# Grouped attention's last four steps: scores made one step ahead in two PSUM banks, the low part of the attended values taken first on VectorE

## The chip, the core and the metric

The kernel runs on one core of a Trainium2 chip. The metric is the device time of one execution in microseconds (us). The engines are TensorE (PE, its weight loads are PEld), VectorE (DVE), ScalarE (ACT), GpSimd (POOL) and SyncE (SP), which issues the DMAs. Each has its own in-order queue of instructions; they wait for one another on semaphores.

## The reference, cut to what matters

The model has four layers, each an attention and a feed-forward part, over x of 8 x 128 tokens and 512 channels in float32. The change is in the attention of the second layer, and one line pair in the mixture of experts behind it:

```python
q = (query @ Wq).reshape(nb, q_len, 32, 128); k, v = ...  # 8 key/value heads
q = q * cos + _rotate_half(q) * sin
k = k * cos + _rotate_half(k) * sin
scores = where(mask == 0, -1e9, q @ k.T / sqrt(128))      # per batch row and head
attn = softmax(scores, axis=-1)
x = (attn @ v) @ Wo                                       # added to the residual
...
moe_out = sum over the 2 chosen of 3 experts of act(h @ w1 + b1) @ w2 + b2
```

## The kernel before

`grouped_attention` goes over G = 8 groups of R = 4 query heads that share one key/value head, and in each group over NB = 8 steps, one for each batch row b of 128 tokens. Step b of group g (number t = 8g + b) does the following:

- TensorE: scores of four heads (line 1017, 128x128 each, bank S_BANK = 3); then the projection of a later half group; the first half (heads 0, 1) of the output product of the step before (`output`, `split_product`, lines 45 to 47); in the last group's steps 4 to 7, where no projection is left, the transposes of rows of the next stage's normalised x (`m.turn_row`, line 151, rows 0 and 1 in step 4, 2 and 3 in step 5, 4 in step 6, 5 in step 7), and in step 7 the first chunk of the mixture's first product; the transposes of the probabilities (line 151, a_prob); the second half of the output; the product of probabilities and values (line 1042, bank OT_BANK).
- VectorE: mask over the scores (line 1178), maximum (1181), bias (1185); in the last group normalised rows of x (`normalise`, line 145); the low part of the attended values of the step before (`o_low`, line 57: the whole minus its fp32r rounding); reciprocal and product that finish the softmax (1196, 1198); then low parts of the transposed rows (`x_low`, line 57), and the residual add (1164) of the step before with its row statistics (122, 123).
- ScalarE: four exponentials (1085), copies of transposed rows (1337), the copy of the transposed probabilities (1097), sums of absolute values of rows (1344), the rounding of the attended values (1102, the high part), and in steps 5 and 6 the rounding of expert weights (1353).
- GpSimd: 1/sqrt(variance) of each row (128, 129), and low parts of the first expert weights in two pieces behind rows 5, 6 and 7 (`low_chunks`, line 57).
- SyncE: the loads; the first three expert matrices are loaded once the last values are made.

The output product needs both parts of the attended values of the step before, so TensorE waits for `o_low` (`low_ready`). It needs the probabilities for their transposes (`prob_ready`). The order within each engine is written out by hand. Steps 4 to 7 of the last group stand behind the loop over groups, as straight code (`group(G - 1, last=True)`). Values of v are projected into V_BANK = 2, which nothing uses once the last copy of v is made. `Mixture.first_product` puts its chunks in turn into banks 2 and 3 (PRE_BANK + u % 2).

Of the kernel before, what the change touches and what calls it, by code (L numbers as in the profile page):

```python
# [11 lines left out]
ACT = mybir.ActivationFunctionType  # L12
AX = mybir.AxisListType

P = 128
NB = 8
# [802 lines left out]
def grouped_attention(k, dram, a, tiles, m):  # L819
# [20 lines left out]
    fill, gate, one, negmax, bias, total, inv = (tiles[n] for n in (  # L840
        "fill", "gate", "one", "negmax", "bias", "total", "inv"))
    TURNED_IN = {4: (0, 1), 5: (2, 3), 6: (4,), 7: (5,)}
    S = {n: k.sem("a1_" + n) for n in (
        "qk_ready",
        "turned", "rotated", "v_ready", "v_copied", "s_ready", "bias_ready", "exp_ready", "prob_ready",
# [112 lines left out]
    @block.tensor  # L958
    def _(pe):
        def unit(g, half, h):  # L960

            project(g, half, [-1, 0] if h == 0 else [h])
            values(g, 4 * half + h)

        def project(g, half, heads):
            for j in heads:
                r = 10 * g + rotation(half, j)
                bank = QK_BANK + rotation(half, j) % 2
                if half == 0 and j < 0:
                    pe.wait_ge(wk_loaded, 16 * (g + 1))  # L970
                elif half == 0:
                    pe.wait_ge(S["split"], 2 * (2 * R * g + j + 1))
                after_first(pe, S["turned"], r - 1)
                for c in range(C):
                    tok = slice(half * HALF, (half + 1) * HALF)
                    if j < 0:
                        last = nc.tensor.matmul(ps[:, bank, :], wk[:, c, :], k.ctxT[:, c, tok],  # L977
                                                start=c == 0, stop=c == C - 1)
                    else:
                        last = split_product(nc, ps[:, bank, :], parts(wq, j, c), parts(xT, c, tok),  # L980
                                             c == 0, c == C - 1)
                last.then_inc(S["qk_ready"], 1)

        def values(g, b):
            after_first(pe, S["v_copied"], 8 * g + b)
            for c in range(C):
                last = nc.tensor.matmul(ps[:, V_BANK, 0:HD], k.ctxT[:, c, b * P:(b + 1) * P], wv[:, g, c, :],  # L987
                                        start=c == 0, stop=c == C - 1)
            last.then_inc(S["v_ready"], 1)

        def output(g, b, heads):

            t = 8 * g + b
            if heads[0] == 0:
                output_waits(g, b)
            for h in heads:
                last = split_product(nc, ps[:, Y_BANK + b % 2, :],
                                     [oT[:, b % 2, part, h * P:(h + 1) * P] for part in (HI, LO)],
                                     parts(wo, g % 2, h), h == 0, h == R - 1)
            if heads[-1] == R - 1:  # L1000
                last.then_inc(S["y_ready"], 1)

        def output_waits(g, b):
            t = 8 * g + b
            if b == 0:
                pe.wait_ge(S["split"], 4 * R * (g + 1))
            pe.wait_ge(S["low_ready"], NB + t + 1)
            after_first(pe, S["y_added"], t - 1)

        def step(g, b, project):  # L1010
            t = 8 * g + b
            turned_rows = () if project else TURNED_IN.get(b, ())
            if b % 4 == 0:
                pe.wait_ge(S["rotated"], 10 * g + 5 * (b // 4 + 1))
            after_first(pe, S["exp_ready"], R * t)
            for h in range(R):
                last = nc.tensor.matmul(ps[:, S_BANK, h * P:(h + 1) * P], qT[:, h, b * P:(b + 1) * P],  # L1017
                                        kT[:, b * P:(b + 1) * P], start=True, stop=True)
            last.then_inc(S["s_ready"], 1)
            if b < 4:  # L1020
                unit(g, 1, b)
            elif project:
                unit(g + 1, 0, b - 4)
            if before(g, b):
                output(*before(g, b), (0, 1))
            for row in turned_rows:
                if row == 0:
                    pe.wait_ge(S["turned"], 10 * G)
                m.turn_row(pe, row)
            if not project and b == NB - 1:  # L1030
                pe.wait_ge(S["v_copied"], G * NB)
                m.first_product(pe, 0, [0])
            pe.wait_ge(S["prob_ready"], t + 1)
            after_first(pe, S["pt_copied"], t)
            k.transpose4(PT_BANK, prob[:, b % 2, :, :].rearrange("p h k -> p (h k)")).then_inc(S["pt_ready"], 1)
            if before(g, b):
                output(*before(g, b), (2, 3))
            pe.wait_ge(S["pt_copied"], t + 1)
            pe.wait_ge(S["v_copied"], t + 1)
            if before(g, b):  # L1040
                pe.wait_ge(S["low_ready"], NB + t)
            nc.tensor.matmul(ps[:, OT_BANK, :], v[:, b, :], probT[:, b % 2, :], start=True, stop=True)\  # L1042
              .then_inc(S["ot_ready"], 1)


        k.arrived(pe, "a1_wv")
        k.arrived(pe, "ctxT_again")
        project(0, 0, [-1])
        for b in range(NB):
            pe.wait_ge(k.xn_ready, NB * 2 + b + 1)  # L1050
            after_first(pe, S["low_ready"], b - 1)
            k.transpose4(4 + b % 2, k.xn[:, b % 2, :]).then_inc(k.xt_ready, 1)
            if b == 4:
                pe.wait_ge(S["low_ready"], 4)
            if b >= 4:
                project(0, 0, [b - 4])
                values(0, b - 4)
        pe.wait_ge(S["low_ready"], NB)

        def group(g, last=False):  # L1060
            for b in range(NB):
                step(g, b, not last)

        group(0)
        with pe.Fori(1, G - 1) as g:
            group(g)
        group(G - 1, last=True)
        m.first_product(pe, 0, [1])
        output(G - 1, NB - 1, range(R))
        pe.wait_ge(S["y_added"], G * NB - 1)  # L1070

    @block.scalar
    def _(act):
# [5 lines left out]
        def step(g, b, project):  # L1079
            t = 8 * g + b  # L1080
            slot = b % 2
            act.wait_ge(S["bias_ready"], t + 1)
            after_first(act, S["pt_ready"], t - 1)
            for h in range(R):
                nc.scalar.activation(prob[:, slot, h, :], ps[:, S_BANK, h * P:(h + 1) * P], ACT.Exp,  # L1085
                                     bias=bias[:, slot, h:h + 1], scale=scale,
                                     accum_out=total[:, slot, h:h + 1]).then_inc(S["exp_ready"], 1)
            if b < 4:
# [37 lines left out]
    def _(dve):  # L1126
# [43 lines left out]
        def step(g, b, project, last):  # L1170
            t = 8 * g + b
            own = own0 + OWN * t
            slot = b % 2
            scores = ps[:, S_BANK, :].rearrange("p (h k) -> p h k", h=R)

            dve.wait_ge(S["s_ready"], t + 1)
            nc.vector.memset(gate[:, :], 0.0)
            nc.vector.copy_predicated(scores, hidden[:, b, :].unsqueeze(1).to_broadcast([P, R, P]),  # L1178
# [8 lines left out]
            next_g, half, h = (g, 1, b) if b < 4 else (g + 1, 0, b - 4)  # L1187
            if h == 0 and (project or b < 4):
                turn(next_g, half, -1)
            if last and b in TURNED_IN:  # L1190
                for row in TURNED_IN[b]:
                    m.normalise(dve, row)
            if before(g, b):
                o_low(*before(g, b))
            dve.wait_ge(S["exp_ready"], R * (t + 1))
            nc.vector.reciprocal(inv[:, slot, :], total[:, slot, :]).then_inc(k.dve_own, 1)
# [41 lines left out]
class Mixture:  # L1238
# [80 lines left out]
    def first_product(self, pe, n, chunks=range(C)):  # L1319

        e, half, S = n // 2, n % 2, self.S
        pe.wait_ge(S["w_low"], 2 * e + 1)
        pe.wait_ge(S["xt_low"], 4 * half + 4)
        for f in chunks:
            u = C * n + f
            after_first(pe, S["act_ready"], u - 1)
            for c in range(C):
                last = split_product(self.k.nc, self.k.ps[:, self.PRE_BANK + u % 2, :],
                                     parts(self.w[2 * e % self.SLOTS], c, slice(f * P, (f + 1) * P)),
                                     parts(self.xT, c, slice(half * self.HALF, (half + 1) * self.HALF)),  # L1330
                                     c == 0, c == C - 1)
            last.then_inc(S["pre_ready"], 1)
# [42 lines left out]
def mixture_of_experts(k, ctx, dram, m, table, ahead):  # L1375
# [91 lines left out]
    def _(act):  # L1467
        def activations(n, f):

            e, u = n // 2, C * n + f  # L1470
            act.wait_ge(S["pre_ready"], u + 1)
            after_first(act, S["act_low"], u - C + 1)
            nc.scalar.activation(act_whole[:, f, :], ps[:, PRE_BANK + u % 2, :], FUNCS[e],
                                 bias=b1[:, e, f:f + 1]).then_inc(S["act_ready"], 1)
            if f == 0:
                after_first(act, S["out_ready"], 4 * (n - 1))
            act.wait_ge(S["act_ready"], u + 1)
            nc.scalar.copy(act_T[:, n % 2, HI, f, :], act_whole[:, f, :]).then_inc(S["act_high"], 1)
# [1104 lines left out]
```

## Time and profile before

| | us |
|---|---|
| median of 3 runs | 1280.83 |
| lowest, highest | 1279.87, 1281.56 |
| profiled execution | 1281.14 |
| its span, first to last instruction | 1279.3 |
| step 4 of the last group starts its line 1042 product of step 3 at | 818.05 |
| end of the stretch in question | 866.78 |

Times inside the span are in us from its start. The engines' busy times overlap. A row of a timeline gives start, duration, engine, source line, what is written and read, how often, and in brackets how long the engine was idle before and what ended that. Durations overlap where an instruction starts before the one ahead has ended.

### The profile page before, as it was taken

The page shows a single profiled execution, that of the slowest core. Times are in us where ns is not written, and L with a number is a line of the kernel's source. Part 1 is how long each engine was busy: PE and PEld are TensorE (multiplying, and loading weights), DVE is VectorE, ACT ScalarE, POOL GpSimd, SP SyncE. Part 2 cuts the span into 40 slices and gives each one's busy share as a digit, 9 for nine tenths or more (in the row PEclk, how much of TensorE's full clock was granted, in tenths as well). Part 3 has the DMA queues.
Part 4 walks back from the last instruction along what each step waited for, and adds up shares of the span by engine and source line. Part 5 has one row for each costly group of instructions (what it writes and reads, how often), then busy time and mean ns, then how long its engine had stood idle before and what let it go on. Part 6 is the DMA issues. An engine that isn't in the chain of part 4 may idle for free. (4 is left out here: it accounts for less than half of the span.)

```text
span 1279.3 us, 17406 instructions
## 1 busy us (share of the span) xinstructions
PE 1177.8 (92%) x5816; PEld 853.5 (67%) x5816; DVE 896.2 (70%) x1561; ACT 418.0 (33%) x1122; POOL 493.2 (39%) x463
## 2 busy tenths in 40 slices
PE   5999698899999999999999999869999889988886
PEld 4876645677877777777778777756788645544553
DVE  5688556776777776777676777755663679848997
ACT  4341202222322233322233232344333054411554
POOL 3282524644344434434434433223120204354552
PEclk9999799999999999999999999979999999989999
DMA  6000601101101010110110100202110120000001
GB/s 240 1 1 10 227 20 33 50 26 30 38 26 33 25 41 25 27 38 25 33 33 25 33 25 14 99 1 91 72 66 1 52 76 1 1 0 1 1 2 66
DMA packets 23770, 51.34 MB, mean 40 GB/s; under 512 B 4322, under 2 KB 5347, under 8 KB 22307
## 3 DMA queue, kind: packets, MB, share of 16 engines
q1 hardware_dynamic: 23714, 50.63, 12.1%
q8 instruction: 32, 0.52, 0.2%
q14 instruction: 24, 0.19, 0.0%
HBM read 48.52 MB, written 2.10 MB: 40 GB/s over the span
## 5 line engine op out<-in xcount | busy, mean ns | idle before, releaser
L911 POOL TENSOR_TENSOR a_qT<-a_turned 128x512 f32<-128x512 f32 x64 | 81.6, 1275 | 270.9 <-DVE a_turned L1156 270.9
L1085 ACT ACTIVATE a_prob<-ps,a_bias 128x128 f32<-128x128 f32 x256 | 90.7, 366 | 172.1 <-DVE a_bias L1185 172.1
L45 PE MATMUL ps<-a_xT,a_wq 128*128 128x512 f32 x320 | 138.0, 431 | 4.5 <-issue 4.3
L45 PE MATMUL ps<-a_wo,a_oT 128*128 (+1 forms) x256 | 113.4, 443 | 15.1 <-DVE a_oT L57 14.9
L47 PE MATMUL ps<-a_xT,a_wq 128*128 128x512 f32 x320 | 126.6, 396 | 0.0
L46 PE MATMUL ps<-a_xT,a_wq 128*128 128x512 f32 x320 | 126.2, 394 | 0.0
L1178 DVE COPY_PREDICATED ps<-a_mask,a_fill 128x512 f32<-128x512 int32 x64 | 72.2, 1127 | 67.1 <-issue 66.5
L128 POOL TENSOR_SCALAR varpe<-meanvar 128x1 f32<-128x1 f32 x64 | 31.4, 491 | 193.2 <-DVE meanvar L123 193.2
L47 PE MATMUL ps<-a_wo,a_oT 128*128 (+1 forms) x256 | 103.0, 402 | 0.0
L46 PE MATMUL ps<-a_wo,a_oT 128*128 (+1 forms) x256 | 101.7, 397 | 0.0
L1017 PEld LDWEIGHTS ps<-a_kT,a_qT 128*128 128x128 f32 x512 | 66.6, 193 | 42.6 <-issue 39.5
L1017 PE MATMUL ps<-a_kT,a_qT 128*128 128x128 f32 x512 | 69.9, 280 | 7.2 <-POOL a_qT L911 6.6
L45 PEld LDWEIGHTS ps<-a_xT,a_wq 128*128 128x128 f32 x320 | 61.1, 191 | 19.8 <-issue 8.5
L1102 ACT CAST a_oT<-ps 128x512 fp32r<-128x512 f32 x64 | 37.5, 587 | 104.7 <-PE ps L1042 104.7
L46 PEld LDWEIGHTS ps<-a_xT,a_wq 128*128 128x128 f32 x320 | 61.2, 191 | 14.3 <-issue 3.8
L987 PEld LDWEIGHTS ps<-a_wv,ctxT 128*128 128x128 f32 x512 | 67.0, 191 | 5.4
L1164 DVE TENSOR_TENSOR x<-x,ps 128x512 f32<-128x512 f32 x64 | 44.0, 688 | 37.1 <-PE ps L47 36.8
L47 PEld LDWEIGHTS ps<-a_xT,a_wq 128*128 128x128 f32 x320 | 60.6, 189 | 13.4
L1097 ACT COPY a_probT<-ps 128x512 f32<-128x512 f32 x64 | 37.6, 587 | 93.4 <-PE ps L151 93.4
L987 PE MATMUL ps<-a_wv,ctxT 128*128 (+1 forms) x512 | 67.4, 275 | 0.0
L1042 PE MATMUL ps<-a_probT,a_v 128*128 128x512 f32 x128 | 65.4, 592 | 0.7 <-ACT a_probT L1097 0.7
L1154 DVE TENSOR_TENSOR a_turned<-ps,a_tables 128x512 f32<-128x512 f32 x80 | 54.7, 684 | 16.1 <-PE ps L977 14.8
(328 smaller groups left out, 2786.0 us busy)
## 6 DMA issues: line engine op xcount, KB each, us to landing
a_piece<-in_a_wq SPq DMA_DIRECT2D x32, 256.0 KB, 2.6
a_piece<-in_a_wo SPq DMA_DIRECT2D x32, 256.0 KB, 3.0
ctxT<-in_ctxT SPq DMA_DIRECT2D x5, 1024.0 KB, 7.4
ctxT<-in_f_w SPq DMA_DIRECT2D x4, 1024.0 KB, 6.8
x<-in_x SPq DMA_DIRECT2D x8, 256.0 KB, 8.6
f_w<-in_f_w SPq DMA_DIRECT2D x2, 1024.0 KB, 6.9
a_wk<-in_a_wk SPq DMA_DIRECT2D x8, 256.0 KB, 2.6
a_wv<-in_a_wv SPq DMA_DIRECT2D x1, 2048.0 KB, 12.1
```

Source lines behind the costliest of these rows:

```text
L45: nc.tensor.matmul(out, weights[HI], moving[HI], start=first, stop=False)
L46: nc.tensor.matmul(out, weights[HI], moving[LO], start=False, stop=False)
L47: return nc.tensor.matmul(out, weights[LO], moving[HI], start=False, stop=last)
L911: nc.gpsimd.tensor_tensor(dst, turned[:, slot, 0, :], turned[:, slot, 1, :], ALU.add)\
L987: last = nc.tensor.matmul(ps[:, V_BANK, 0:HD], k.ctxT[:, c, b * P:(b + 1) * P], wv[:, g, c, :], start=c == 0, stop=c == C - 1)
L1017: last = nc.tensor.matmul(ps[:, S_BANK, h * P:(h + 1) * P], qT[:, h, b * P:(b + 1) * P], kT[:, b * P:(b + 1) * P], start=True, stop=True)
L1042: nc.tensor.matmul(ps[:, OT_BANK, :], v[:, b, :], probT[:, b % 2, :], start=True, stop=True)\
L1085: nc.scalar.activation(prob[:, slot, h, :], ps[:, S_BANK, h * P:(h + 1) * P], ACT.Exp, bias=bias[:, slot, h:h + 1], scale=scale, accum_out ...
L1097: nc.scalar.copy(probT[:, slot, :], ps[:, PT_BANK, :]).then_inc(S["pt_copied"], 1)
L1154: nc.vector.tensor_tensor(turned[:, slot, 0, :], bank, cos[:, tok], ALU.mult)
L1164: nc.vector.tensor_tensor(k.x[:, b, :], k.x[:, b, :], ps[:, Y_BANK + b % 2, :], ALU.add)\
L1178: nc.vector.copy_predicated(scores, hidden[:, b, :].unsqueeze(1).to_broadcast([P, R, P]), fill[:, :].unsqueeze(1).to_broadcast([P, R, P])) ...
```

## The change

In the last group, scores of steps 5 and 7 go to bank 2, those of 4 and 6 to bank 3. Step 4 makes the scores of 4 and 5, step 5 those of 6, step 6 those of 7, step 7 none. VectorE takes the low part of the attended values at the head of steps 4 to 7 rather than behind the bias and the normalised rows. The mixture's chunks swap banks.

```diff
+    def scores_bank(b, last):
+        return ps[:, V_BANK if last and b in (5, 7) else S_BANK, :]
...
+        def scores(b, last_group):
+            bank = scores_bank(b, last_group)
+            for h in range(R):
+                last = nc.tensor.matmul(bank[:, h * P:(h + 1) * P], qT[:, h, b * P:(b + 1) * P],
+                                        kT[:, b * P:(b + 1) * P], start=True, stop=True)
+            last.then_inc(S["s_ready"], 1)
...
             after_first(pe, S["exp_ready"], R * t)
-            for h in range(R):
-                last = nc.tensor.matmul(ps[:, S_BANK, h * P:(h + 1) * P], qT[:, h, b * P:(b + 1) * P],
-                                        kT[:, b * P:(b + 1) * P], start=True, stop=True)
-            last.then_inc(S["s_ready"], 1)
+            if project or b <= 4:
+                scores(b, not project)
+            if not project and 4 <= b < NB - 1:
+                if b == 4:
+                    pe.wait_ge(S["v_copied"], G * NB)
+                scores(b + 1, True)
...
-            scores = ps[:, S_BANK, :].rearrange("p (h k) -> p h k", h=R)
-
+            scores = scores_bank(b, bool(last)).rearrange("p (h k) -> p h k", h=R)
+            early = last and b >= 4
+
+            if early:
+                o_low(*before(g, b))
             dve.wait_ge(S["s_ready"], t + 1)
...
-            if before(g, b):
+            if before(g, b) and not early:
                 o_low(*before(g, b))
...
-                last = split_product(self.k.nc, self.k.ps[:, self.PRE_BANK + u % 2, :],
+                last = split_product(self.k.nc, self.k.ps[:, self.PRE_BANK + (u + 1) % 2, :],
```

The exponentials and the mixture's activations read the banks so chosen.

## Rows read from the trace of the kernel before

**Rows 1.** The page: busy us of each engine over the span.
```profile
PE 1177.8 (92%) x5816; PEld 853.5 (67%) x5816; DVE 896.2 (70%) x1561; ACT 418.0 (33%) x1122; POOL 493.2 (39%) x463
```

**Rows 2.** Windows cut at line 1042's starts: from:to, length, busy, granted clock, DMA.
```profile
818.05:829.14 11.09, 7.85 (x35) 6.26 (x34) 6.90 (x14) 3.85 (x12) 4.32 (x9) 0.85 0.55 231
829.14:840.12 10.98, 7.70 (x35) 6.15 (x34) 6.88 (x14) 5.53 (x18) 1.07 (x2) 0.84 0.00 0
840.12:852.35 12.23, 8.42 (x31) 6.64 (x30) 6.94 (x12) 5.76 (x15) 3.75 (x4) 0.72 0.00 0
852.35:866.78 14.43, 9.87 (x44) 7.73 (x43) 7.42 (x12) 5.67 (x14) 3.52 (x4) 0.88 0.00 1
866.78:889.58 22.80, 19.68 (x93) 12.70 (x92) 10.64 (x17) 10.70 (x21) 7.64 (x8) 1.00 0.31 113
```

**Rows 3.** Waits from 818 to 890: us in total, times, longest.
```profile
PE ps L45 <- DVE a_oT L57: 14.9, 4, 4.6
```

**Rows 4.** Timeline of VectorE in step 5.
```profile
830.79 0.18 DVE L123 BATCH_NORM_AGGREGATE meanvar<-stats 128x2 f32<-128x6 f32 x1
831.10 0.70 DVE L1178 COPY_PREDICATED ps<-a_mask,a_fill 128x512 f32<-128x512 int32 x1
...
832.56 0.17 DVE L1185 TENSOR_SCALAR a_bias<-a_negmax 128x4 f32<-128x4 f32 x1
832.67 1.00 DVE L145 TENSOR_SCALAR xn<-x,meanvar,rstd 128x512 f32<-128x512 f32 x2
833.59 0.69 DVE L57 TENSOR_TENSOR a_oT<-ps,a_oT 128x512 fp32r<-128x512 f32 x1
...
834.51 0.69 DVE L1198 TENSOR_TENSOR a_prob<-a_prob,a_inv 128x512 f32<-128x512 f32 x1
```

**Rows 5.** Timeline of ScalarE in step 5: high part, first and last of the exponentials.
```profile
830.20 0.59 ACT L1102 CAST a_oT<-ps 128x512 fp32r<-128x512 f32 x1 [1.73 <-PE ps L1042]
...
832.76 0.37 ACT L1085 ACTIVATE a_prob<-ps,a_bias 128x128 f32<-128x128 f32 x1 [0.75 <-DVE a_bias L1185]
...
834.06 0.21 ACT L1085 ACTIVATION_READ_ACCUMULATOR a_prob<-ps,a_bias 128x1 f32 x1
```

**Rows 6.** Timeline of TensorE, steps 4 to 7.
```profile
826.79 1.06 PE L151 MATMUL ps<-ident,a_prob 128*128 128x128 f32 x4
...
830.00 1.05 PE L1017 MATMUL ps<-a_kT,a_qT 128*128 128x128 f32 x8
...
834.33 0.50 PE L45 MATMUL ps<-a_wo,a_oT 128*128 128x512 f32 x1 [3.28 <-DVE a_oT L57]
...
838.30 0.60 PE L151 MATMUL ps<-ident,a_prob 128*128 128x128 f32 x4
838.65 0.48 PE L45 MATMUL ps<-a_wo,a_oT 128*128 128x512 f32 x1
...
849.42 1.06 PE L151 MATMUL ps<-ident,a_prob 128*128 128x128 f32 x4
...
862.13 0.48 PE L45 MATMUL ps<-a_xT,a_wq 128*128 128x512 f32 x1
...
864.95 0.60 PE L151 MATMUL ps<-ident,a_prob 128*128 128x128 f32 x4
```

**Rows 7.** Timeline of GpSimd in steps 6 and 7.
```profile
843.64 2.67 POOL L57 TENSOR_TENSOR a_wq<-ctxT,a_wq 128x512 fp32r<-128x512 f32 x2 [0.44 <-ACT a_wq L1353]
...
855.40 2.48 POOL L57 TENSOR_TENSOR a_wq<-ctxT,a_wq 128x512 fp32r<-128x512 f32 x2
```

**Rows 8.** Timeline of VectorE in step 7.
```profile
855.77 0.92 DVE L1185 TENSOR_SCALAR a_bias<-a_negmax 128x4 f32<-128x4 f32 x1
856.60 1.56 DVE L145 TENSOR_SCALAR xn<-x,meanvar,rstd 128x512 f32<-128x512 f32 x1
```

**Rows 9.** Timelines of VectorE and GpSimd in the mixture.
```profile
902.62 6.94 DVE L57 TENSOR_TENSOR f_act<-a_turned,f_act 128x512 fp32r<-128x512 f32 x4
...
904.01 5.00 POOL L57 TENSOR_TENSOR a_wq<-ctxT,a_wq 128x2048 fp32r<-128x2048 f32 x1 [8.82 <-ACT a_wq L1353]
```

More of the change, by code:

```diff
@@ L1083, in step @@
             after_first(act, S["pt_ready"], t - 1)
+            bank = scores_bank(b, not project)
             for h in range(R):
-                nc.scalar.activation(prob[:, slot, h, :], ps[:, S_BANK, h * P:(h + 1) * P], ACT.Exp,
+                nc.scalar.activation(prob[:, slot, h, :], bank[:, h * P:(h + 1) * P], ACT.Exp,
                                      bias=bias[:, slot, h:h + 1], scale=scale,
@@ L1189, in step @@
                 turn(next_g, half, -1)
-            if last and b in TURNED_IN:
+            if early:
                 for row in TURNED_IN[b]:
                     m.normalise(dve, row)
-            if before(g, b):
+            if before(g, b) and not early:
                 o_low(*before(g, b))
@@ L1472, in activations @@
             after_first(act, S["act_low"], u - C + 1)
-            nc.scalar.activation(act_whole[:, f, :], ps[:, PRE_BANK + u % 2, :], FUNCS[e],
+            nc.scalar.activation(act_whole[:, f, :], ps[:, PRE_BANK + (u + 1) % 2, :], FUNCS[e],
                                  bias=b1[:, e, f:f + 1]).then_inc(S["act_ready"], 1)
```

## The prediction

> **What bounds the kernel now.** I read the page first: TensorE is busy for 1177.8 of 1279.3 us [rows 1], so the first question is whether this stretch is one of the few where it is not. The table of windows answers that. I cut it at the start of each step's product of values and probabilities (line 1042), so that each row spans one of the four steps of the change, 4 to 7 of the last group. They last 11.09, 10.98, 12.23 and 14.43 us, together 48.73, and TensorE is busy 7.85, 7.70, 8.42 and 9.87 us of them; in the 22.80 us behind them, 19.68 [rows 2]. Its granted clock falls there to 0.85, 0.84, 0.72 and 0.88, and is 1.00 behind them. A step is thus not bound by TensorE's work but by a chain through four engines. The table of waits names what TensorE waits for: VectorE's low part of the attended values (a_oT, line 57), four times, 14.9 us in all, the longest 4.6 [rows 3].
>
> Then the timeline of one step, counted from its start at t = 0 (829.14; step 5). ScalarE copies the high part of the attended values at 1.06 and is done at 1.65 [rows 5]. VectorE ends the row statistics at 1.83, masks the scores from 1.96, takes the maximum, ends the bias at 3.59, normalises two rows of x in 1.00, and only at 4.45 takes the low part, which it could have taken at 1.83 [rows 4]. ScalarE's exponentials run from 3.62 to 5.13 [rows 5]; VectorE's last product of the softmax ends at 6.06 [rows 4]. TensorE has waited 3.28 us and starts the first half of the output product at 5.19; then come eight transposes of x; the transposes of the probabilities start at 9.16, though the probabilities were ready at 6.06 [rows 6]. So 3.1 us of each step is TensorE's work that started late, because the low part stood fourth in VectorE's queue.
>
> **The change, part by part.** *The low part first.* It moves from 4.45 to about 1.87 (behind the statistics, 1.83) and lasts 0.69, so the output product can start at 2.6 rather than 5.19. The price: mask, maximum, bias, exponentials and the last product stand behind it and move by 0.64 to 0.7, from 1.96 to 2.6 at the mask, so the probabilities are ready at 6.75, not 6.06. What it leaves behind is cover: normalisation and low part filled the 1.51 us of exponentials; now only normalisation (1.00) does, which costs nothing.
>
> Is TensorE free at 6.75? Six products take 1.47 (838.65 on, inside the 1.82 from the transposes at 838.30 to the next step's start at 840.12 [rows 2, 6]), so the first half of the output is done at 4.1. The normalised rows come at 4.2 + 1.0 = 5.2, their eight transposes at full clock end by 5.7. So yes: the probability chain through VectorE and ScalarE becomes the bound, and the transposes of the probabilities start at 6.8. Behind them lie four transposes and six products until the next step: 1.82 us at full clock (step 5), 2.35 in step 4 and 2.93 in step 6, where the clock was lower [rows 2, 6].
>
> *Scores one step ahead in two banks.* I cost this at nothing. TensorE makes eight score records in the same place (behind line 1042), only for the next step. With the low part first, the mask starts at 2.6, while scores made as before would end at 1.91 (830.00 + 1.05 [rows 6]); what hides them is the add, statistics and low part on VectorE. Alone, without the other part, it would be worth at most the 0.13 us between the statistics' end and the mask [rows 4]. Step 4 makes scores twice (+1.0 us of TensorE, until 2.95, so the output product starts 0.3 late, hidden, since the transposes wait for the normalised rows until 4.7), and step 7 none (-1.0, in idle time). The added wait for the last copy of values is on a copy of the step before. The swapped banks of the first product change no order: its first chunk goes to the bank of step 6's scores, whose exponentials are done long before.
>
> *Steps 6 and 7 and GpSimd.* In step 6 GpSimd takes low parts of the next stage's weights from t = 3.52 (843.64), two in 2.67 us; in step 7 from 3.05, two in 2.48 [rows 7]. Under them VectorE's 128x4 bias took 0.92 us rather than 0.17, and the normalisation 1.56 for one row rather than 1.00 for two [rows 4, 8]: VectorE waited until a GpSimd instruction ended. In step 6 the bias ended at 3.6 just before GpSimd; moved to 4.05 it falls under the first one and ends at about 4.95. Then exponentials to 6.5, last product 7.45, transposes 7.5. In step 7 the bias is held already (ended 4.34); the mask now starts first and pushes GpSimd to about 3.3, so the bias ends at 4.7, the normalised row comes at 6.1 rather than 5.81.
>
> The Trainium skill (SBUF — State Buffer, section "SBUF: two separate sides") says that the port pair of VectorE and GpSimd is an exclusive lock held for the whole instruction by whichever starts first. That speaks against this change, as it moves VectorE's work under GpSimd's; rows 8 agree as far as a hold until the end of the first GpSimd instruction. If GpSimd's second instruction also won the pair, step 6's bias would end at 6.3 and the sum be 1.3 less; in step 7 of this trace VectorE got in between the two.
>
> *Sum, per step.* Step 4: 6.8 + 1.83 = 8.6 at full clock, for 11.09: gain 2.45. Step 5: 8.6 for 10.98: 2.35. Step 6: 7.5 + 1.83 = 9.35; I take 9.9, for half of its present loss to the clock (2.93 - 1.82 = 1.1): gain 2.3. Step 7: the first weights' product (2.82 us, 862.13 to 864.95 [rows 6]) is what TensorE does before the transposes; it starts at 6.1 + 0.4 = 6.5 rather than 9.78: 6.5 + 2.82 + 1.83 = 11.15, with 0.75 for a partly slow clock 11.9, for 14.43: gain 2.5. Together **9.6 us**. Behind step 7 everything (products, loads that wait for TensorE, the routing chain) hangs on TensorE's and VectorE's progress, so the whole gain should reach the end. The profiled execution took 1281.14 us, span 1279.3; the runs' median is 1280.83, 0.3 less. 1280.83 - 9.6 = **1271.2**.
>
> Bounds. Upper: full clock in all four steps gives 2.45 + 2.35 + 2.9 + 3.3 = 11.0; if step 6's bias also escapes the hold (0.7 to 0.8), 11.8: 1269.0. Lower: the half clock throughout doubles every TensorE term. Steps 4 and 5: output 2.6 to 5.5, transposes to 6.9, then 3.65: 10.5, gains 0.6 and 0.5. Step 6: 7.5 + 3.65 = 11.15, gain 1.1. Step 7: 6.15 + 0.7 + 5.64 + 3.65 = 16.1, a loss of 1.7. Sum +0.5: 1280.3. I stay near the top, since the four idle stretches beside which the clock fell (14.9 us in all, the longest 4.6 [rows 3]) shrink to under 1 us in steps 4 and 5 and to about 2 in 6 and 7.
>
> **Rivals.** (A) *The clock stays low.* TensorE still waits in every step, only in shorter pieces, and a granted clock of 0.72 to 0.88 as now [rows 2], or less in step 7, where the long product lies behind a 2 us gap, takes half of the gain or more: 1274.5 to 1280.3. Against it: the share of time in which TensorE is busy rises.
>
> (B) *Given back behind the four steps.* Where GpSimd's long low part (5.00 us) meets VectorE's four low parts, those take 6.94 us rather than 4 x 0.69 [rows 9]. If the shift brings one more such meeting, 4.2 us go: 1275.4; two: 1279.6, no change. Against it: both are started by the same ScalarE progress, which moves as a whole.
>
> (C) *Slower.* The half clock lasts beyond the steps. In the 22.80 us behind them TensorE is busy 19.68 at full clock [rows 2]; each us of that work at half clock costs one more. From the lower bound (+0.5) slower by over 0.2% (2.6 us) needs more than 3.1 us of such work; with 6 us of it, 1286.3. Against it: the clock was full there even behind today's four slow steps.
>
> (D) *TensorE was not really late*: the probability chain bounds the steps already and the 0.7 us is added four times: 1283.6. Rows 4 and 6 speak against it (ready at 6.06, used at 9.16).
>
> **Chances.** The forecast case (gain 7 to 11.5) 0.76; better still 0.04; A 0.10; B 0.06; C and D 0.02 each. The likeliest one's own range is 1269.3 to 1273.8; for 8 in 10 I reach into A: 1268.5 to 1276.5. A measurement of this kernel tells about 0.2% (2.6 us) from no change. A and B hold some 0.04 within it: faster 0.92, same 0.05, slower 0.03.
>
> **What the profile of the changed kernel would show.** Right: a_oT's low part directly behind the statistics; TensorE's four waits for it of under 1 us; probability transposes 6.7 to 7 us into steps 4 and 5, about 7.5 into 6; steps of about 8.6, 8.6, 9.9 and 11.9 us; granted clock above 0.9 in steps 4 and 5; bias in step 6 of 0.9 us, held by GpSimd. The rest of the span as before, shifted. Wrong: if transposes of x still end after the probabilities are ready; if the clock column is below 0.8; if the 22.80 us behind grow; or if the mask waits for scores after all.

## The result

The changed kernel took 1268.78 us (median of 4 runs, 1266.66 to 1270.49); the kernel before, beside it, 1281.19 (1279.87 to 1282.37). The ratio is 0.9895 with a 95% interval of 0.9876 to 0.9914: faster by 1.05%, which of 1280.83 us is 13.4 us (11.0 to 15.9). The two medians by themselves give 12.4 us. I had forecast 1271.2, 9.6 us less. The median lies just inside my range (from 1268.5); the ratio times 1280.83 gives 1267.4, just outside.

The profiled execution took 1269.31 us, span 1267.5, so 11.8 us of span less than before. The windows of the changed kernel, cut as in [rows 2] at the starts of the product of values and probabilities (line 1056 there):

```profile
819.29:827.69 8.40, 7.26 (x44) 5.51 (x43) 6.61 (x14) 3.65 (x12) 4.13 (x9) 1.00 0.73 305
827.69:836.04 8.35, 6.54 (x36) 4.75 (x35) 6.63 (x14) 5.47 (x18) 0.79 (x2) 1.00 0.00 0
836.04:846.50 10.46, 7.34 (x31) 5.24 (x30) 7.52 (x12) 5.71 (x15) 3.28 (x4) 0.87 0.00 0
846.50:857.68 11.18, 8.16 (x36) 5.65 (x34) 7.02 (x12) 5.68 (x14) 3.67 (x4) 0.97 0.01 1
857.68:880.48 22.80, 19.68 (x93) 12.70 (x92) 10.64 (x17) 10.69 (x21) 7.65 (x8) 1.00 0.31 113
```

The four steps last 38.39 us rather than 48.73: 10.34 less. The 22.80 us behind them are the same to the hundredth. Look at the clock column beside the lengths: it was 0.85, 0.84, 0.72, 0.88 and is 1.00, 1.00, 0.87, 0.97.

VectorE in step 5 (start 827.69), to read beside [rows 4]:

```profile
829.34 0.18 DVE L123 BATCH_NORM_AGGREGATE meanvar<-stats 128x2 f32<-128x6 f32 x1
829.43 0.66 DVE L57 TENSOR_TENSOR a_oT<-ps,a_oT 128x512 fp32r<-128x512 f32 x1
830.02 0.69 DVE L1196 COPY_PREDICATED ps<-a_mask,a_fill 128x512 f32<-128x512 int32 x1
...
831.47 0.17 DVE L1203 TENSOR_SCALAR a_bias<-a_negmax 128x4 f32<-128x4 f32 x1
831.58 1.00 DVE L145 TENSOR_SCALAR xn<-x,meanvar,rstd 128x512 f32<-128x512 f32 x2
833.21 0.18 DVE L1214 RECIPROCAL a_inv<-a_total 128x4 f32<-128x4 f32 x1 [0.63 <-ACT a_prob L1100]
833.42 0.69 DVE L1216 TENSOR_TENSOR a_prob<-a_prob,a_inv 128x512 f32<-128x512 f32 x1
```

And TensorE, beside [rows 6]:

```profile
830.15 0.50 PE L45 MATMUL ps<-a_wo,a_oT 128*128 128x512 f32 x1 [0.55 <-DVE a_oT L57]
...
832.18 1.11 PE L151 MATMUL ps<-ident,xn 128*128 128x128 f32 x8 [0.38 <-DVE xn L145]
834.17 0.66 PE L151 MATMUL ps<-ident,a_prob 128*128 128x128 f32 x4 [0.87 <-DVE a_prob L1216]
```

The low part starts 1.74 us into the step, the output product at 2.46, the probabilities' transposes at 6.48 (they were at 4.45, 5.19 and 9.16). TensorE now waits three times for 0.4 to 0.9 us rather than once for 3.28, and its last wait is for the probabilities: in this step the chain through VectorE and ScalarE is the bound, as foreseen.

### The profile page after: what moved, and what is told of

Same layout as the page of the kernel before. It is cut to its first block and busy times, and to the rows that moved or that the text cites. A ratio compares the mean times of both kernels' runs of the same rounds, so it can differ in the third digit from the quotient of the medians.

```text
span 1267.5 us, 17406 instructions
## 1 busy us (share of the span) xinstructions
PE 1171.1 (92%) x5816; PEld 847.1 (67%) x5816; DVE 896.4 (71%) x1561; ACT 417.9 (33%) x1122; POOL 492.8 (39%) x463
## 5 line engine op out<-in xcount | busy, mean ns | idle before, releaser
L45 PE MATMUL ps<-a_wo,a_oT 128*128 (+1 forms) x256 | 112.0, 438 | 2.8 <-issue 1.4
L47 PE MATMUL ps<-a_wo,a_oT 128*128 (+1 forms) x256 | 101.5, 397 | 0.0
L46 PE MATMUL ps<-a_wo,a_oT 128*128 (+1 forms) x256 | 100.4, 392 | 0.0
L1179 DVE TENSOR_TENSOR x<-x,ps 128x512 f32<-128x512 f32 x64 | 44.0, 687 | 38.7 <-PE ps L47 38.5
## 6 DMA issues: line engine op xcount, KB each, us to landing
a_wv<-in_a_wv SPq DMA_DIRECT2D x1, 2048.0 KB, 11.9
```

Of the source, the lines that this page charges most:

```text
L45: nc.tensor.matmul(out, weights[HI], moving[HI], start=first, stop=False)
L46: nc.tensor.matmul(out, weights[HI], moving[LO], start=False, stop=False)
L47: return nc.tensor.matmul(out, weights[LO], moving[HI], start=False, stop=last)
L1179: nc.vector.tensor_tensor(k.x[:, b, :], k.x[:, b, :], ps[:, Y_BANK + b % 2, :], ALU.add)\
```

## The experiments

Step lengths below are of one profiled execution each; ratios are to the kernel before on the same chip.

**The changed kernel again** (`changed_again`, no edit).

> The changed kernel once more, to separate the gain of the four steps from what lies outside them. Theory 1 (the gain is the four steps' 10.3 us, 48.73 to 38.39, and the rest of the 11.8 between the two profiles is TensorE's clock falling at other moments in the last layers): the four steps last 38.4 us again within 0.5, the stretch from the load of a_late to the end is between 260 and 264 us and differs from the first profile's 260.98 by up to 2 us, and the time is 9.5 to 12 us under the kernel before. Rival (the change shortens the last layers too): that stretch is again 261.0 within 0.5, and the gain 12 to 13.5 us.

Ratio 0.9888 (0.9854 to 0.9923). Steps 8.37, 8.37, 10.61, 10.84: 38.19 us. From the first load of a_late to the end it took 264.75 us, in the first profile 260.98, in the kernel before 263.68. So the 2.7 us that the first pair of profiles showed in the last layers are not the change's. The four steps repeat as theory 1 has it, but its two other numbers are missed: 264.75 us lies outside 260 to 264 and is 3.8 us from the first profile, and the ratio is worth 14 us, not 9.5 to 12. From the end of step 7 to that load it takes 148.8 us in every profile of this study.

**The low part's place alone** (`low_first_alone`).

```diff
+            early = last and b >= 4
...
+            if early:
+                o_low(*before(g, b))
             dve.wait_ge(S["s_ready"], t + 1)
...
-            if before(g, b):
+            if before(g, b) and not early:
                 o_low(*before(g, b))
```

> The kernel before with only the low part of the attended values moved to the head of steps 4 to 7; scores stay in one bank and in their own step, and the banks of the mixture are as before. Theory 1 (the low part's place is the whole cause, scores ahead are hidden because the mask starts behind the low part anyway): the four steps last 38.4 us within 0.5, equal to the changed kernel within 0.2%. Rival (scores ahead carry a share: the mask waits for scores, or TensorE is held by them): the steps last 39.5 us or more, each 0.3 us or more longer than in the changed kernel.

Ratio 0.9907 (0.9874 to 0.9941), the windows:

```profile
822.42:830.78 8.36, 6.61 (x35) 4.69 (x34) 6.61 (x14) 3.65 (x12) 4.12 (x9) 1.00 0.74 308
830.78:839.16 8.38, 6.56 (x36) 4.75 (x35) 6.64 (x14) 5.48 (x18) 0.79 (x2) 1.00 0.00 0
839.16:849.57 10.41, 7.28 (x32) 5.20 (x31) 7.54 (x12) 5.70 (x15) 3.29 (x4) 0.88 0.00 0
849.57:860.79 11.22, 9.10 (x43) 6.71 (x42) 7.02 (x12) 5.67 (x14) 3.73 (x4) 0.96 0.01 1
```

38.37 us: the whole gain in the steps. Scores ahead and the swapped banks add nothing to it there.

**Scores ahead alone** (`scores_ahead_alone`): the changed kernel with the low part where it was.

```diff
-            if early:
-                o_low(*before(g, b))
             dve.wait_ge(S["s_ready"], t + 1)
...
-            if before(g, b) and not early:
+            if before(g, b):
                 o_low(*before(g, b))
```

> The changed kernel with the low part back in its old place behind bias and normalised rows; scores one step ahead in two banks, swapped banks in the mixture. Theory 1: four steps of 48.2 to 48.9 us (at most 0.13 us each less than 48.73), the time that of the kernel before within 0.2%. Rival (scores ahead carry a share): 1 us or more below the kernel before in the four steps.

Ratio 0.9967 (0.9945 to 0.9989), steps 9.45, 10.76, 9.88, 15.57: 45.66 us. This went against my expectation of nothing. Two of its windows and two rows of VectorE and GpSimd in step 6:

```profile
819.79:829.24 9.45, 7.10 (x43) 5.67 (x42) 6.80 (x14) 3.66 (x12) 4.32 (x9) 1.00 0.65 272
...
840.00:849.88 9.88, 7.27 (x31) 5.65 (x30) 6.63 (x12) 5.62 (x15) 3.90 (x4) 0.83 0.00 0
```
```profile
843.32 0.55 DVE L145 TENSOR_SCALAR xn<-x,meanvar,rstd 128x512 f32<-128x512 f32 x1
...
843.52 2.72 POOL L57 TENSOR_TENSOR a_wq<-ctxT,a_wq 128x512 fp32r<-128x512 f32 x2 [0.34 <-ACT a_wq L1369]
```

In step 6 the mask starts 0.10 us behind the start of the statistics' last instruction rather than 0.31 (841.65 to 841.75, before 841.77 to 842.08, which is 0.05 us behind the end of its scores), and that little is enough for the normalised row to start ahead of GpSimd and take 0.55 us, where before it took 1.53. In step 4 the clock is 1.00 rather than 0.85, with 1.05 us more work on TensorE. The 3.1 us are a net sum: step 7, where TensorE has no scores of its own, is 1.1 us longer than before, with 5.59 us of idle time in front of the output product rather than 4.56 and a granted clock of 0.78 rather than 0.88. So I formed a second theory: much of the gain is TensorE's clock, not lateness.

**The low part behind the bias** (`low_behind_bias`): in all four steps behind the bias and ahead of the normalised rows.

```diff
-            if early:
-                o_low(*before(g, b))
             dve.wait_ge(S["s_ready"], t + 1)
...
             if early:
+                o_low(*before(g, b))
                 for row in TURNED_IN[b]:
```

> The changed kernel with the low part behind the bias but ahead of the normalised rows. Theory 1 with its price (the low part in front of the mask delays the probabilities by 0.6 us in each step, and in step 6 puts the bias under GpSimd's low part): the exponentials start 0.6 us earlier, the first output product 1.7 us later (4.2 us into the step), steps 4 and 5 then end within 0.3 us of the changed kernel's 8.40 and 8.35 since TensorE's transposes of x are now the last, step 6 is 1 us shorter than 10.46 with its bias at 0.17 us, step 7 is 0.3 us longer than 11.18. In all 0.5 to 1 us under the changed kernel. Rival (the output product's start is what sets the step): all four steps 1.5 us longer, 44 us in all.

Ratio 0.9914 (0.9886 to 0.9942), steps 8.51, 8.22, 9.39, 13.19: 39.31 us. Steps 4 to 6 as expected; step 7 not: there the bias falls under GpSimd (1.22 us), the output product behind it starts 5.1 us into the step, and the clock falls to 0.87. So the four steps are 0.9 us longer than the changed kernel's, where I had expected 0.5 to 1 us less.

**One more low part** (`low_part_twice`).

```diff
             dve.wait_ge(S["s_ready"], t + 1)
+            if early:
+                low_part(nc.vector, turned[:, b // 2 % 2, b % 2, :], ps[:, OT_BANK, :], oT[:, (b - 1) % 2, HI, :])
```

> The changed kernel with one more low part on VectorE in front of the mask in steps 4 to 7, written to a tile that nothing reads. Theory 1 (the chain through VectorE and ScalarE from the low part to the probabilities sets steps 4 and 5): they grow by its 0.6 to 0.7 us each, to 9.0 to 9.1; step 6 grows by 0 to 1.2 (the bias waits under GpSimd's first low part already, and may now fall under the second), step 7 by 0 to 0.7. In all 1.5 to 3 us. Rival (TensorE's queue sets the steps, as in the kernel before): steps 4 and 5 stay at 8.4.

Ratio 0.9972 (0.9956 to 0.9988), steps 9.01, 8.96, 10.64, 12.94: 41.55 us. The first two grow by their 0.6 us each, so VectorE's chain sets them. Step 6 hides it under GpSimd's hold. Step 7 grows by 1.8, more than I expected. The mask itself, which reads two tensors of SBUF, met GpSimd's low part, but the normalised row behind it then took 0.54 us rather than 1.56, and its transposes started only 0.2 us later in the step (6.25 us, in the changed kernel 6.06). The other 1.6 us lie behind them, where the first weights' product now ran partly at the half clock:

```profile
853.13 1.68 DVE L1198 COPY_PREDICATED ps<-a_mask,a_fill 128x512 f32<-128x512 int32 x1
...
856.46 0.84 PE L151 MATMUL ps<-ident,xn 128*128 128x128 f32 x4 [2.14 <-DVE xn L145]
```
```profile
850.21:863.15 12.94, 9.31 (x36) 6.71 (x35) 7.33 (x13) 5.57 (x14) 3.72 (x4) 0.87 0.01 1
```

**The kernel before with filler** (`before_with_filler`): transposes that nothing reads, in TensorE's idle time of all four steps.

```diff
+            if not project and b >= 4:
+                for _ in range(7):
+                    k.transpose4(PT_BANK, kT[:, 0:4 * P])
             if before(g, b):
                 output(*before(g, b), (0, 1))
```

> The kernel before with 28 more 128-column transposes on TensorE in each of steps 4 to 7 (of kT, into the bank of the turned probabilities, overwritten), behind the scores, while it waits for the low part: 2.45 us of the 3.2 to 4.6 us of idle time. Nothing else changes. It splits the gain of 10.3 us into order and clock. Theory 1 (most is the order; the clock is the smaller part): granted clock near 1.00 in the four steps, which then last 10.3, 10.1, 10.9 and 13.4, in all 44 to 46 us, so 3 to 4.5 us of the 10.3 are the clock's and 6 to 7 the order's. Rival (the clock is the main cause of the gain): 42 us or less. Second rival (the filler doesn't lift the clock): 48.7 within 0.5.

Ratio 0.995 (0.9931 to 0.9969). It does strictly more work than the kernel before, in the same order:

```profile
821.12:830.60 9.48, 9.30 (x64) 7.80 (x63) 6.79 (x14) 3.66 (x12) 4.31 (x9) 1.00 0.65 270
830.60:840.00 9.40, 9.18 (x64) 7.88 (x63) 6.83 (x14) 5.39 (x18) 1.07 (x2) 1.00 0.01 2
840.00:849.51 9.51, 8.75 (x59) 7.43 (x58) 6.95 (x12) 5.64 (x16) 3.76 (x4) 1.00 0.00 0
849.51:862.53 13.02, 11.50 (x72) 9.65 (x70) 7.44 (x12) 5.74 (x15) 3.55 (x4) 1.00 0.00 0
```

41.41 us at a clock of 1.00 throughout: the rival held. The low clock cost the kernel before 7.3 us in these steps. The 28 transposes took 3.22 us, not the 2.45 I had counted, but they end about 0.2 us before the low part in steps 4 and 5, so they delay nothing; and the meetings with GpSimd are as before (bias 0.93 us in step 7, rows 1.55 and 1.57). In step 5 the output product starts 5.18 us into the step, as before (5.19), and the transposes of the probabilities at 7.57 rather than 9.16:

```profile
835.78 0.50 PE L45 MATMUL ps<-a_wo,a_oT 128*128 128x512 f32 x1 [0.22 <-DVE a_oT L57]
...
838.17 0.60 PE L151 MATMUL ps<-ident,a_prob 128*128 128x128 f32 x4
```

**Filler in the changed kernel** (`filler_6_7`).

```diff
                 output(*before(g, b), (0, 1))
+            if not project and b >= 6:
+                for _ in range(4):
+                    k.transpose4(PT_BANK, kT[:, 0:4 * P])
```

> The changed kernel with 16 more 128-column transposes on TensorE (of kT, into the bank of the turned probabilities, overwritten) in its idle time of steps 6 and 7, between the first output product and the transposes of x: 1.4 us of idle time of 2.2 filled. Theory 1 (what is left of the low clock, 0.84 to 0.87 in step 6, comes of that idle time): granted clock 1.00 in step 6 and 7, step 6 at 9.3 to 9.5, step 7 at 10.8 to 11: 1 us less. Rival (the clock falls for the idle time of the steps in front, or at moments of its own): clock as before, step 6 at 10.4 or more.

Steps 8.37, 8.35, 9.23, 10.85: 36.80 us, clock 1.00 in all. Step 6 gained 1.2 us, a little more than expected. The whole kernel's ratio, 0.9899 (0.9872 to 0.9927), doesn't tell it from the changed kernel.

**A little filler in one step** (`before_filler_step_4`).

```diff
+            if not project and b == 4:
+                for _ in range(3):
+                    k.transpose4(PT_BANK, kT[:, 0:4 * P])
             if before(g, b):
                 output(*before(g, b), (0, 1))
```

> The kernel before with 12 more transposes (1.05 us, as much as one step's scores) on TensorE in step 4 only, behind its scores, overwritten. Theory 2 (scores ahead keeps the clock up in step 4 just because TensorE has 1 us more to do in that step's idle time): step 4 at 9.5 us with a granted clock of 1.00, steps 5 to 7 as in the kernel before (10.8 to 11, 12.2, 14.4, within 1). Rival (the clock of step 4 is chance): step 4 at 11 with a clock of 0.85.

One execution:

```profile
817.57:826.99 9.42, 7.49 (x47) 6.04 (x46) 6.79 (x14) 3.65 (x12) 4.30 (x9) 1.00 0.65 272
826.99:837.86 10.87, 7.59 (x35) 5.98 (x34) 6.83 (x14) 5.38 (x18) 1.07 (x2) 0.84 0.00 0
```

Step 4 became 1.67 us shorter by 12 added transposes; steps 5 to 7 (10.87, 12.05, 14.37) stayed within 0.2 us, at the clocks of before (0.84, 0.72, 0.88). That is scores ahead's effect in step 4 without scores ahead.

**Scores ahead with filler** (`ahead_with_filler`): the filler of before_with_filler in scores_ahead_alone.

> Scores one step ahead, the low part in its old place, and the filler of the kernel before_with_filler (28 transposes per step behind the scores, overwritten). It asks whether the 3.1 us that scores ahead alone took off the four steps (48.73 to 45.66) is order or clock. Theory 2 (mostly clock and the meeting with GpSimd; the order alone is worth the 0.2 us by which the mask starts earlier behind the statistics, 0.10 rather than 0.31 us): four steps of 40.2 to 41.2 against 41.41 with filler and without scores ahead. Rival (order, 0.8 us per step): 38.5 or less.

Steps 9.90, 9.18, 8.73, 14.68: 42.49 us; ratio 0.9948 (0.9926 to 0.997). It misses the number. With 16 scores and 28 transposes TensorE was never idle in step 4 (busy 9.90 of 9.90), so the filler delayed the output product, and in step 7 the clock fell to 0.88. In step 5 scores ahead is worth 9.40 - 9.18 = 0.22 us of order, the expected 0.2; without filler, at the same clock of 0.84 in both, it was 10.98 - 10.76 = 0.22 as well. In step 6 it is 9.51 - 8.73 = 0.78, with the normalised row ahead of GpSimd. So the rival's 0.8 us per step is excluded in step 5. Its sum of 38.5 is not tested: with the filler TensorE had almost no idle time left to give back in steps 4 to 6 (busy 9.16 of 9.18 in step 5, 8.65 of 8.73 in step 6).

**The low part behind the bias in step 6 only** (`behind_bias_in_6`).

```diff
-            if early:
+            if early and b != 6:
                 o_low(*before(g, b))
...
             if early:
+                if b == 6:
+                    o_low(*before(g, b))
                 for row in TURNED_IN[b]:
```

> The changed kernel with the low part behind the bias in step 6 only. Theory 1 (in step 6 the low part in front pushes the bias under GpSimd's low part, in step 7 it doesn't): steps 4, 5, 7 as in the changed kernel (8.4, 8.4, 10.8 to 11.2), step 6 at 9.4, as where the low part stood behind the bias in all four: 1.1 us under the changed kernel in the four steps, 37.1 us. Rival (a step's start shifts the next one's meeting with GpSimd, or the clock falls elsewhere, and gives it back): step 7 above 12 us, or step 6 above 10.

Ratio 0.9875 (0.9852 to 0.9898), the lowest of the study; its interval overlaps the changed kernel's. Steps 8.35, 8.37, 9.41, 10.82: 36.95 us, by profile 1.4 less than the changed kernel's 38.39 and 1.2 less than the 38.19 of its second profile.

**That with filler too** (`both_with_filler`): 5 times `transpose4` ahead of the output product in step 6, 4 times behind it in step 7.

> The changed kernel with the low part behind the bias in step 6 only, 20 filler transposes behind the scores in step 6 and 16 behind the first output product in step 7 (overwritten). Theory 2 (with clock 1.00 nothing but the order is left): steps 8.4, 8.4, 8.4 to 8.6, 10.85: 36.0 us, 2.3 under the changed kernel and 0.9 under the kernel with the low part behind the bias in step 6. Rival (the meeting of the normalised row with GpSimd sets step 6 whatever the clock): step 6 at 9.2 or more.

```profile
834.34:843.05 8.71, 7.99 (x51) 6.55 (x50) 7.11 (x12) 5.62 (x15) 3.89 (x4) 1.00 0.00 0
843.05:853.92 10.87, 9.38 (x52) 7.32 (x51) 6.94 (x12) 5.71 (x15) 3.42 (x4) 1.00 0.01 2
```

With 8.36 and 8.39 for steps 4 and 5: 36.33 us, the shortest. Step 6 is 0.1 above the expected range: the last softmax product takes 1.57 us under GpSimd. Ratio 0.9901 (0.9879 to 0.9923), not told from that of the changed kernel or of `behind_bias_in_6`: half a microsecond is below what whole runs tell.

**The kernel before again** (`before_again`).

> The kernel before, unchanged, for a second profile of it and as a measure of what cannot be told apart. Theory 2 (the four steps of the kernel before lose about 7 us to the half clock, at moments that differ from execution to execution, which spreads its time): ratio 1.000 within 0.2%; the four steps between 46 and 51 us, granted clock in them 0.72 to 0.9; the stretches outside as in the other profiles (mixture 148.8, last layers 261 to 265.4). Rival (48.73 is fixed and the spread comes only from outside the steps): 48.7 within 0.2 again with the same clocks, 0.85, 0.84, 0.72, 0.88.

Ratio 1.0002 (0.9986 to 1.0018). The windows:

```profile
816.10:827.19 11.09, 7.85 (x36) 6.26 (x35) 6.89 (x14) 3.85 (x12) 4.31 (x9) 0.85 0.56 236
827.19:838.17 10.98, 7.71 (x36) 6.15 (x35) 6.92 (x14) 5.54 (x18) 1.07 (x2) 0.84 0.00 0
838.17:850.45 12.28, 8.47 (x32) 6.68 (x31) 6.93 (x12) 5.74 (x15) 3.74 (x4) 0.72 0.00 0
850.45:864.94 14.49, 9.94 (x43) 7.76 (x42) 7.42 (x12) 5.67 (x14) 3.52 (x4) 0.88 0.00 1
```

48.84 us with the same four clocks as [rows 2]. My theory that these falls move from execution to execution is wrong as far as these profiles show, the unfilled steps of `before_filler_step_4` among them: in the steps they belong to the order of the work. The spread is elsewhere: the steps begin at 816.1 in one and 818.05 in the other.

## Where the prediction was right, and where it was wrong

- *What moves and what it then waits for*: right. The low part at 1.74 (forecast 1.87), the output product at 2.46 (2.6), the transposes of the probabilities at 6.48 (6.8) in step 5. The price was smaller than I had put it: the mask moved from 1.96 to 2.33, by 0.37 us and not 0.64 to 0.7, since before it had waited for its scores (830.00 + 1.05, mask at 831.10 [rows 4, 6]) and now waits for nothing but the low part. `low_part_twice` shows that the probability chain is the bound in steps 4 and 5.
- *Step lengths*: 8.40, 8.35, 10.46, 11.18 for 8.6, 8.6, 9.9, 11.9. The gains were thus 2.7, 2.6, 1.8 and 3.2 us for 2.45, 2.35, 2.3 and 2.5. In step 6 the bias was held under GpSimd as worked out (1.03 us, ended at 4.81; forecast 4.95), and the transposes began at 7.35 (7.5); but the stretch from there to the next step took 3.11 us at the half clock, where I had allowed 2.4. Step 7 nearly kept its clock (0.97) and came out at my full-clock sum (11.15); at 1.00, in `changed_again`, it took 10.84.

```profile
839.82 1.03 DVE L1203 TENSOR_SCALAR a_bias<-a_negmax 128x4 f32<-128x4 f32 x1
840.77 1.56 DVE L145 TENSOR_SCALAR xn<-x,meanvar,rstd 128x512 f32<-128x512 f32 x1
...
839.56 2.49 POOL L57 TENSOR_TENSOR a_wq<-ctxT,a_wq 128x512 fp32r<-128x512 f32 x2 [0.73 <-ACT a_wq L1371]
```

- *The lock rule* of the Trainium skill (SBUF — State Buffer, "SBUF: two separate sides"): the bias waited to the end of GpSimd's first instruction and the row to the end of the second, as it says; the 1.3 us more that it would have cost had the second one won the bias did not come. The page limits the rule to VectorE instructions in a two-port mode or with two SBUF inputs, which the prediction left out; here the low part, one input of which is in PSUM, took 0.68 us under GpSimd in step 6 of the kernel before, no more than elsewhere. `low_part_twice` adds the mask, 1.68 us for 0.69.
- *Scores ahead at nothing*: right for this change (38.37 without them, 38.39 with). Wrong for them alone: I gave at most 0.13 us, the four steps lost 3.1. The 0.2 us of order were there, but I had priced only the order, not the clock and not the start ahead of GpSimd.
- *The step that failed in the mechanism* is "So 3.1 us of each step is TensorE's work that started late, because the low part stood fourth in VectorE's queue". The 3.1 us were read in step 5 alone. There, at full clock and with the order of before (`before_with_filler`), the transposes of the probabilities start 7.57 us into the step and the probabilities are ready at 6.06: 1.5 us are the order, of which the change gave back 1.1 (6.48), since it makes the probabilities themselves 0.4 us later; the other 1.6 (9.16 - 7.57) are the half clock in TensorE's work from the start of the output product to these transposes. Over the four steps: the kernel before at full clock takes 41.41 us, so 7.3 were lost to the clock; the changed kernel at full clock takes 36.80 and still loses 1.6. The change thus took 5.7 us off the clock's loss and 4.6 off the order, 10.3 in all. The sum came near (9.6) because I subtracted new steps, mostly at full clock, from old ones at the low clock, so the clock's part was in it without being named, and because the misses of step 6 (0.5 too much) and step 7 (0.7 too little) ran against each other; that is luck. I listed the clock as a rival that would eat gain, and it was the larger part of the gain.
- *The term that failed in the size* is the one for everything outside the four steps, put at nothing ("The rest of the span as before, shifted"), with no room for it in the range. The steps gave 10.3 us. The ratio says 13.4 us (11.0 to 15.9), and 10.3 lies outside that interval; the medians say 12.4. The pair of profiles has 11.8, of which 1.5 come from elsewhere: the steps began 1.24 us later and the last layers were 2.7 shorter. Over the profiles of this study the start of the steps lies between 816.1 and 822.4 and the last layers take 261.0 to 265.4 us in no order that follows the edits. The whole runs say the same. Take the four steps of its profile from the mean time of each kernel's executions: that leaves 1230 to 1231 us for the changed kernel and 1232 to 1235 for the kernel before, but 1234.3 for `low_first_alone`, with the same 38.37 us in the steps, 1233.5 for `filler_6_7`, 1230.7 for `behind_bias_in_6` and 1237.2 for `low_part_twice`. So 2 to 3 us of the gain lie outside the steps, where kernels with equal work differ by as much; that the change causes them is not shown, and their cause stays open.
- *The rivals*: given back behind the steps (B) did not happen, 22.80 and 148.8 us are unchanged; slower (C, D) neither. Of A, the clock that stays low, step 6 had most: 0.87, and 1.2 of the 1.6 us that `filler_6_7` gave back.

## What to carry to other kernels

When one engine's idle time sits beside a granted clock below 1.00, a step's length has two causes, and the timeline alone doesn't separate them. Filling the idle time with work that nothing reads does, as long as the filler ends before the wait would: what it gives back is the clock's share, what is left is the order's. An instruction that another engine waits for need not stand as early as its input allows. Here the head of the step, against the place behind the bias, made no difference in steps 4 and 5 (16.75 and 16.73 us together), saved 2.0 us in step 7 (11.18 and 13.19), and cost 1.1 in step 6 (10.46 and 9.39), where it pushed the bias under GpSimd.

## What the runs showed that I had not expected

- Added work made the kernel faster: 112 transposes of 128 columns in four steps gave 0.5% (0.9931 to 0.9969), 12 of them 1.67 us in one step.
- Steps 4 and 5 of the changed kernel ran at 1.00 although TensorE still waits in them, in pieces of 0.3 to 0.9 us; step 6, with one piece of 2.23 us, at 0.87.
- The granted clocks of the four steps repeated to the hundredth in a second profile, on the way to a different total.
- Over the 82 executions of the kernel before in these comparisons, 1276.86 to 1288.68 us, the time follows the mean granted clock (0.976 to 0.963) with a correlation of -0.91: some 9 us for each 0.01. So the spread of this kernel goes mostly with the clock's.
- A mask whose scores were made a step earlier starts 0.10 us behind the start of the statistics' last instruction, one with scores made in its own step 0.31. The difference is a wait for the scores: they end 0.26 us behind that start (842.03 in step 6 of the kernel before), the mask starts 0.05 us later (842.08).
